# One list of steps for the whole FFN of a Mamba-2 and mixture-of-experts block, ranking first, and the shared layer in two halves

## The chip, the core and the metric

The kernel runs on one core of a Trainium2 chip: TensorE (PE) with its weight loads (PEld), VectorE (DVE), ScalarE (ACT), GpSimd (POOL), and SyncE (SP), which only issues DMAs. Each engine has its own instruction stream, and the streams meet at semaphores. The metric is the device time of one execution in microseconds. Before the change it is 684.5 us, the median of three runs (683.9 to 685.86).

## What is computed

The input is 8 sequences of 1024 tokens of width 128. First an attention-free mixer is added (its norm, projection, causal convolution, scan in chunks, gate and output projection), then a mixture of experts. Only the second half matters here:

```
x = x + layernorm(mixer(layernorm(x)))
xn = layernorm(x)
scores = sigmoid(xn @ gate_W) * route_scale              # 8 experts
top 2 of 8 by score; weights = their scores / their sum   # gate_full, zero elsewhere
h = gelu(xn @ W1[e] + b1[e])                              # 128 -> 64, for every expert e
expert_out = sum over e of gate_full[e] * (h[e] @ W2[e] + b2[e])
shared = gelu(xn @ Ws1 + bs1) @ Ws2 + bs2                 # 128 -> 64 -> 128
x = x + layernorm(expert_out + shared)
```

All in float32. All eight experts are computed for every token; the gate is zero for six of them.

## The kernel before, in words

Tokens are handled in 16 groups of 512 (four tiles of 128), and two groups are a pair: pair i holds the groups g = 2i (q = 0) and 2i + 1 (q = 1). The mixer runs over the eight sequences with an order written out by hand in the lists FIRST and STEPS; a step name and an index say what each engine does at that place, and every engine walks the same list (emit). The last tokens' norm, transposes and logits are left over after the last sequence; they are the calls emit(NSEQ, 0, False, False, n) with n = 2, 3, 4. From there on it is the FFN.

For one group the FFN is, by engine:
- TensorE: five first-layer matmuls with 512 tokens as columns, the shared one first (L1325, 64 outputs) and then one for each pair of experts (L1319, 128 outputs), alternating over the two halves of the tile proj; four second-layer tiles of 128 tokens (second, L1291 and L1292), each of five matmuls that add up in sx_bank (q = 0) or ys_bank (q = 1). A float32 matmul is two instructions in the trace.
- ScalarE: a gelu of each first-layer result, into two buffers exp_bank (L622) or, for the shared one, into hs (L626).
- VectorE: the product of each gelu with its gates (gated, L1085), into the tile named xbc in the trace.
- the last norm: VectorE's statistics on the second-layer result (last_norm, L863 to L876), a chain of 13 small operations on GpSimd (L773 to L808), ScalarE's apply (L597), GpSimd's addition of x (output, L793), SyncE's store (L437).

The gates of a pair come from its scores in stages: VectorE compares all 8 x 8 scores of a token (compare, L1039), GpSimd masks that (keep_earlier, L783), VectorE sums it in two directions (weigh part 0, L1055 and L1056) and makes ranks and weights of it (weigh part 1, L1061 to L1067). TensorE turns the result (turn, L1303), ScalarE copies it (turned, L604), SyncE writes it to memory (gates_out, L410, and waits for that) and reads it back spread over 64 rows per expert (gates_in, two DMAs of 512 KB per group, L420), and for the shared layer as eight rows of hs (shares_in, L427).

Each engine has a function ffn(i) for one pair; the first pair, the last one or two, and on some engines more, are written out, the others are a loop (Fori) with registers for the addresses. On TensorE a second-layer tile of the group before stands behind each expert matmul. On VectorE the statistics of the group two before stand behind the first product of a group, and the two parts of weigh for pair i + 1 behind the first and the second product of group q = 0. TensorE's turn for pair i + 1 stands after group q = 0. SyncE has for a pair: store, shares_in, gates_out, gates_in, store, shares_in, gates_in.

The names that the prediction uses, with the lines of the profile: L1325 shared layer, L1319 expert layer, L1291 and L1292 second layer, L1303 turn, L622 gelu, L1085 product, L863 statistics, L597 apply, L793 output.

Of the kernel before, what the change touches and what calls it, by code (L numbers as in the profile page):

```python
# [5 lines left out]
def ssd_moe_block(nc, dram, out):  # L6
# [7 lines left out]
    ds = bass.ds  # L14
# [32 lines left out]
    with ExitStack() as ctx:  # L47
# [189 lines left out]

        JOBS = [k for what, k in STEPS if what == "job"]
# [74 lines left out]

        NTAP = KC - 1
# [11 lines left out]
        def _(sp):  # L326
# [19 lines left out]
            load(b1[0:HID, NPAIR:NF], dram["bs1"].unsqueeze(1))  # L346
# [83 lines left out]
            def store(i, q):  # L430
                g = i * 2 + q
                sp.wait_ge(S["ob_done"], g + 3)
# [4 lines left out]
                sp.dma_start(out_v[:, ds(g * MT, MT), :], outb[q]).then_inc(stored[q], 16)  # L437

            gates_out(0)
            gates_in(0, 0)  # L440
            shares_in(0, 0)
            gates_in(0, 1)
            shares_in(0, 1)
            emit(NSEQ, 0, False, False, 2)

            def pair(i, first=0, more=True):
                if first != 1 and first != 2:
                    store(i - 2, 1)
                if first != 1:
                    shares_in(i, 1)  # L450
                if more:
                    gates_out(i + 1)
                    gates_in(i + 1, 0)
                if first != 1:
                    store(i - 1, 0)
                if more:
                    shares_in(i + 1, 0)
                    gates_in(i + 1, 1)

            pair(0, 1)  # L460
            pair(1, 2)
            with sp.Fori(2, NP - 1) as i:
                pair(i)
            pair(NP - 1, more=False)
            store(NP - 2, 1)
            store(NP - 1, 0)
            store(NP - 1, 1)
# [7 lines left out]
        def _(act):  # L475
# [116 lines left out]
            def last_norm(g, q):  # L592
                act.wait_ge(S["fout_newton"], (g + 3) * (NEWTON + 1))
                act.wait_ge(S["ob_done"], g + 1)
# [13 lines left out]
            def ffn(i, more=True):  # L608
                for q in range(2):
                    g = i * 2 + q  # L610
                    for n in range(NF):

                        j = (n - 1) % NF
                        if isinstance(i, int) and i == 0 and q and n == NF - 1:
                            emit(NSEQ, 0, False, False, 4)
                            act.wait_ge(S["lg_read"], NM)
                            route_exp(slice(NT - 2 * PT, NT))
                        act.wait_ge(S["f1_done"], g * NF + n + 1)
                        src = proj_bank[(q * NF + n) % 2]
                        if j < NPAIR:  # L620
                            wait(act, "hg_done", g * NPAIR + j - 1)
                            nc.scalar.activation(hbuf[j % 2], src[:, :], ACT.Gelu, bias=b1[:, j:j + 1]  # L622
                                                 ).then_inc(S["gelu_done"], 1)
                        else:
                            wait(act, "fout_done", g - 1)
# [763 lines left out]
```

## Time and profile before

| | |
|---|---|
| median of the runs | 684.5 us |
| the profiled execution | 686.78 us |
| its span on the core | 685.0 us |
| busy over the span: PE, DVE, ACT, POOL | 80%, 65%, 57%, 51% |
| mean granted clock of TensorE | 0.919 |
| instructions | 12632 |

The span is the time from the first to the last record of the core; the execution takes 1.8 us more. In the rows further down a line of the order of time begins with its start and its length in us, then engine, line, operation, the tile written and the tiles read, and the count of instructions merged into it. A bracket at its end tells how long the engine sat idle before it and what released it. The granted clock is a share of TensorE's 2.4 GHz. A matmul's end is modelled and reaches beyond the start of the next one, so starts are what to compare.

### The profile page before, as it was taken

The numbers are of one execution on the slowest core, as the hardware profiler recorded it, in microseconds if no ns is written. First come the engines' busy times: TensorE is split into PE (matmuls) and PEld (weight loads), VectorE is DVE, ScalarE is ACT, GpSimd is POOL, SyncE is SP. The second block draws the span as 40 slices with busy tenths as digits, with TensorE's granted clock in tenths as the row PEclk, the third lists the DMA queues.
The fourth block names the chain that finished last, engine by engine and source line by source line (L and its number), as shares of the span: only waits on it lengthen the run. The fifth ranks groups of instructions, "written<-read, shape, count | busy, mean of one in ns | idle before, by whom it ended". The sixth has DMA issues, their size and how long they took to land.

```text
span 685.0 us, 12632 instructions
## 1 busy us (share of the span) xinstructions
PE 545.3 (80%) x3326; PEld 364.7 (53%) x3358; DVE 445.2 (65%) x1295; ACT 387.9 (57%) x611; POOL 348.7 (51%) x811
## 2 busy tenths in 40 slices
PE   0886588888888988988888896777488998889882
PEld 0656135455555655655555564566164665557552
DVE  5754248797779678877876987556426656656451
ACT  0855548766776687687668776412334443444441
POOL 5850025466576567475575765655322343443445
PEclk9975579999999999999999998866679999999997
DMA  9300000000000000000000000000532544455432
GB/s 254 75 3 5 16 1 2 18 3 16 19 2 17 19 2 15 17 17 17 3 15 17 1 16 15 1 16 16 126 80 66 140 115 109 108 139 151 101 78 62
DMA packets 35863, 32.48 MB, mean 47 GB/s; under 512 B 7035, under 2 KB 25260, under 8 KB 35819
## 3 DMA queue, kind: packets, MB, share of 16 engines
q1 hardware_dynamic: 34571, 31.53, 18.0%
q10 hardware_dynamic: 1248, 0.48, 0.3%
q8 instruction: 14, 0.23, 0.2%
q14 instruction: 30, 0.25, 0.1%
HBM read 23.05 MB, written 4.65 MB: 40 GB/s over the span
## 4 chain that ended last, share of the span: by engine, by line
PE 29%; DVE 27%; issue 17%; POOL 12%; DMA 6%; ACT 5%; SPq 1%; DVEq 1%; POOLq 1%; ACTq 0%
DVE xbc L964 9%; PE proj L1238 7%; PE ys_bank L1220 4%; DVE st L863 4%; DMA LE<-gates 4%; PE tail_bank L1249 3%; DVE LE L952 2%; DVE mv L867 2%; PE ys_bank L1211 2%; PE proj L1319 2%; PE sx_bank L1291 1%; POOL xn_tile L750 1%; PE tail_bank L1176 1%; POOL pn_c L775 1%; POOL pn_b L774 1%
## 5 line engine op out<-in xcount | busy, mean ns | idle before, releaser
L964 DVE SCALAR_TENSOR_TENSOR xbc<-proj,cw,xbc 128x1021 f32<-128x1021 f32 (+2 forms) x90 | 115.2, 1279 | 13.3 <-ACT xbc L533 11.2
L730 POOL TENSOR_TENSOR Xw<-Xdt,dec_all 128x256 f32<-128x256 f32 x56 | 34.4, 614 | 138.6 <-DVE Xdt L945 138.6
L1238 PE MATMUL proj<-xT_all,w_in 128*128 (+1 forms) x180 | 92.7, 639 | 9.8 <-DVE xbc L964 9.1
L1085 DVE TENSOR_TENSOR xbc<-exp_bank,LE 128x512 f32<-128x512 f32 x64 | 43.5, 690 | 76.7 <-ACT exp_bank L622 52.9
L622 ACT ACTIVATE exp_bank<-proj,b 128x512 f32<-128x512 f32 x64 | 42.3, 661 | 82.1 <-PE proj L1319 57.9
L522 ACT ACTIVATE LE<-exp_bank 128x1024 f32<-128x1024 f32 x64 | 65.5, 1024 | 29.1 <-PE exp_bank L1191 28.9
L1319 PE MATMUL proj<-xT_all,w 128*128 (+1 forms) x128 | 71.2, 642 | 0.8 <-ACT exp_bank L622 0.8
L722 POOL TENSOR_TENSOR LE<-LE,xbc 128x512 f32<-128x512 f32 x56 | 71.2, 1272 | 0.0
L533 ACT ACTIVATE xbc<-proj,cb,cw 128x1024 f32<-128x1024 f32 x30 | 36.1, 1204 | 44.1 <-PE proj L1238 44.1
L773 POOL TENSOR_TENSOR pn_a<-nt_y 128x4 f32<-128x4 f32 (+1 forms) x33 | 6.6, 200 | 98.6 <-DVE mhalf L876 91.9
L1220 PE MATMUL ys_bank<-LE,Xdt 128*64 128x128 f32 x512 | 53.1, 292 | 1.6 <-POOL LE L722 1.3
L1238 PEld LDWEIGHTS proj<-xT_all,w_in 128*128 128x128 f32 x180 | 32.3, 199 | 37.2 <-issue 23.6
L945 DVE TENSOR_TENSOR Xdt<-sx_bank,dt_all 128x256 f32<-128x256 f32 x64 | 26.8, 419 | 38.1 <-PE sx_bank L1200 36.1
L972 DVE TENSOR_TENSOR St<-ys_bank,Sd 128x256 f32<-128x256 f32 x48 | 20.2, 422 | 46.3 <-PE ys_bank L1220 37.4
L1211 PE MATMUL ys_bank<-Xw,Btok 128*128 128x256 f32 x112 | 36.8, 411 | 13.2 <-DVE gbuf L978 7.6
L1291 PEld LDWEIGHTS sx_bank<-w,xbc 128*128 128x128 f32 x256 | 35.4, 202 | 21.7 <-issue 21.6
L978 DVE SCALAR_TENSOR_TENSOR gbuf<-xbc,dskip,ys_bank 128x128 f32<-128x128 f32 x128 | 38.3, 340 | 10.2 <-PE ys_bank L1220 10.2
L1220 PE MATMUL ys_bank<-LE,St 128*64 128x128 f32 x448 | 44.6, 278 | 0.0
L952 DVE TENSOR_TENSOR LE<-LE,sx_bank 128x512 f32<-128x512 f32 x64 | 43.4, 678 | 0.0
L1220 PEld LDWEIGHTS ys_bank<-LE,Xdt 128*64 128x64 f32 x512 | 29.5, 140 | 24.2 <-issue 19.0
L1291 PEld LDWEIGHTS ys_bank<-w,xbc 128*128 128x128 f32 x256 | 32.8, 191 | 16.7 <-issue 16.7
L1291 PE MATMUL sx_bank<-w,xbc 128*128 128x128 f32 x256 | 36.0, 286 | 3.0 <-ACT LE L597 3.0
(171 smaller groups left out, 1312.8 us busy)
## 6 DMA issues: line engine op xcount, KB each, us to landing
LE<-gates SPq DMA_DIRECT2D x32, 512.0 KB, 6.2
x_all<-in_u SPq DMA_DIRECT2D x16, 256.0 KB, 5.5
x_all<-on SPq DMA_DIRECT2D x16, 256.0 KB, 2.3
out_dram<-LE SPq DMA_DIRECT2D x16, 256.0 KB, 2.3
csl<-cs_rows SPq DMA_DIRECT2D x48, 4.0 KB
w<-in_W SPq DMA_DIRECT2D x2, 256.0 KB
w_in<-in_in_proj_w ACTq DMA_DIRECT2D x1, 386.0 KB, 4.4
csr<-cs_rows SPq DMA_DIRECT2D x16, 12.0 KB
```

The costliest lines, as they stand in the source:

```text
L522: nc.scalar.activation(LE[:, k % TPS, :, :], exp_bank[:, :, :], ACT.Exp).then_inc(S["exp_done"], 1)
L622: nc.scalar.activation(hbuf[j % 2], src[:, :], ACT.Gelu, bias=b1[:, j:j + 1]).then_inc(S["gelu_done"], 1)
L722: nc.gpsimd.tensor_tensor(e, e, xbc[:, par, NCONV - 1, tile_of(k)].unsqueeze(1) .to_broadcast([P, H, P]), ALU.mult).then_inc(S["ch_done"], 1)
L952: nc.vector.tensor_tensor(m, m, sx_bank[:, 0:P].unsqueeze(1).to_broadcast([P, H, P]), ALU.mult).then_inc(S["m_done"], 1)
L964: nc.vector.scalar_tensor_tensor(y, seq_cols[pair_of(s, JOBS.index(c))][:, 0:SEQ - late], cw[:, c, i:i + 1], y, ALU.mult, ALU.add).then_in ...
L978: last = nc.vector.scalar_tensor_tensor(gbuf[:, c, tile_of(k)], xbc[:, par, c, tile_of(k)], dskip[:, c:c + 1], ys_bank[:, c * P:(c + 1) * ...
L1085: nc.vector.tensor_tensor(hg[q][j], hbuf[j % 2], gb[q][:, j, :], ALU.mult).then_inc(S["hg_done"], 1)
L1211: mm(ys_bank[:, INTER:2 * INTER], Btok[:, k % 2, :], Xw[:, k % 2, :], start=True, stop=True)
L1220: last = mm(ys_bank[a * HD:(a + 1) * HD, c * P:(c + 1) * P], lhs, LE[:, k, 1 - part, h * P:(h + 1) * P], start=(part == 0), stop=(part == ...
L1238: last = mm(seq_pair[pair_of(s, k)][:, m, :], w_in[:, col:col + P], xT_all[:, ds(at, MW)] if not isinstance(at, int) else xT_all[:, at:at ...
L1291: mm(o, hg[q][j][:, tile_of(t)], w2[:, j, :], start=(j == 0), stop=False)
L1319: mm(proj_bank[(q * NF + n) % 2][:, :], w1[:, j * P:(j + 1) * P], src, start=True, stop=True).then_inc(S["f1_done"], 1)
```

## The change

All five engines now walk one list, PAIR, once for each i from 0 to 8, written out without loops. An entry is a step, the pair it works on (relative to i), and where needed the group q and a number. Each engine takes the entries that concern it. The ranking of pair i + 1 (reduce, weigh) stands first. The leftover steps of the mixer are the entries tail 2, 3 and 4, done at i = 0.

```
+        PAIR = [
+            ('reduce', 1), ('tail', 0, 2), ('weigh', 1), ('gates', 0, 1), ('tail', 0, 3), ('newton', -1, 0),
+            ('first', 0, 0, 0), ('second', -1, 1, 0), ('second', -1, 1, 1),
+            ('first', 0, 0, 1),
+            ('first', 0, 0, 2), ('second', -1, 1, 2), ('apply', -1, 0), ('gated', 0, 0, 0),
+            ('first', 0, 0, 3), ('output', -1, 0), ('store', -1, 0), ('gated', 0, 0, 1), ('gated', 0, 0, 2),
+            ('first', 0, 0, 4), ('second', -1, 1, 3), ('stats', -1, 1), ('newton', -1, 1),
+            ('first', 0, 1, 0), ('turn', 1), ('gates_out', 1), ('gated', 0, 0, 3), ('gates', 1, 0), ('shares', 0, 1),
...
+            ('first', 0, 1, 3), ('gated', 0, 1, 0), ('compare', 2), ('apply', -1, 1), ('second', 0, 0, 0),
+            ('gated', 0, 1, 1), ('output', -1, 1), ('tail', 0, 4), ('store', -1, 1),
+            ('first', 0, 1, 4), ('gated', 0, 1, 2), ('second', 0, 0, 1), ('shares', 1, 0), ('keep', 2),
+            ('gated', 0, 1, 3), ('second', 0, 0, 2), ('scores', 0), ('second', 0, 0, 3), ('stats', 0, 0),
+        ]
```

The first layer on TensorE, with a semaphore instruction (settle) ahead of each; the shared one is two matmuls of 256 tokens whose outputs lie in rows 0 to 63 and 64 to 127 of the same columns. ScalarE's shared gelu becomes two of 256 columns, and the shared bias is loaded for both halves of the rows:

```
+            def first(g, q, n):
+                j = (n - 1) % NF
+                wait(pe, "gelu_done", g * NF + n - 1)
+                settle(pe)
+                bank = proj_bank[(q * NF + n) % 2]
+                if j < NPAIR:
...
+                else:
+                    for a in range(2):
+                        at = g * MW + a * MW // 2
...
+                        last = mm(bank[a * HID:(a + 1) * HID, 0:MW // 2], w1[:, NPAIR * P:], src, start=True, stop=True)
...
-                            nc.scalar.activation(hs[0:HID, q, :], src[0:HID, :], ACT.Gelu, bias=b1[0:HID, j:j + 1]
+                    for a in range(2):
+                        last = nc.scalar.activation(hs[0:HID, q, a * MW // 2:(a + 1) * MW // 2],
+                                                    src[a * HID:(a + 1) * HID, 0:MW // 2], ACT.Gelu,
+                                                    bias=b1[a * HID:(a + 1) * HID, j:j + 1])
```

keep_earlier(i) no longer waits for the whole ranking of the pair before, only for its two reductions:

```
-                wait(pool, "weighed", i * WEIGH)
+                wait(pool, "weighed", (i - 1) * WEIGH + 2)
```

TensorE at the start of the FFN, before and then after: the turn of the first ranking, the first pair's first layer, and the leftover transposes (into tail_bank) and logits (into bt_bank). The first pair has no second layer of a group before it.

```order
L1303 MATMUL bt_bank<-ident,xbc 64x128
L1325 MATMUL proj<-xT_all,w 64x512
L1319 MATMUL proj<-xT_all,w 128x512 x4
L1303 MATMUL bt_bank<-ident,xbc 64x128
L1268 MATMUL tail_bank<-ident,xn_tile 128x128 x4
L1275 MATMUL bt_bank<-w_gate,stage 128x8 x4
L1325 MATMUL proj<-xT_all,w 64x512
```

```order
L1323 MATMUL bt_bank<-ident,xbc 64x128
L1270 MATMUL tail_bank<-ident,xn_tile 128x128 x4
L1277 MATMUL bt_bank<-w_gate,stage 128x8 x4
L1297 MATMUL proj<-xT_all,w 64x256 x2
L1292 MATMUL proj<-xT_all,w 128x512 x4
L1297 MATMUL proj<-xT_all,w 64x256 x2
L1323 MATMUL bt_bank<-ident,xbc 64x128
L1292 MATMUL proj<-xT_all,w 128x512 x3
```

The leftover transposes and logits moved ahead of the first layer of the first pair, and the second turn moved from behind four expert matmuls to behind the second shared layer.

TensorE in a middle pair. Before, the end of group q = 0 and the start of q = 1; after, a whole q = 0 and the first layer of q = 1 (L1313 and L1314 are the second layer, L1292 an expert matmul, L1297 the shared one).

```order
L1291 MATMUL ys_bank<-w,xbc 128x128 x4
L1292 MATMUL ys_bank<-w,hs 128x128
L1301 ISA
L1303 MATMUL bt_bank<-ident,xbc 64x128
L198 ISA
L1325 ISA
L1325 MATMUL proj<-xT_all,w 64x512
L1319 MATMUL proj<-xT_all,w 128x512
L1285 REGISTER_ALU
L1288 ISA
L1291 MATMUL sx_bank<-w,xbc 128x128 x4
L1292 MATMUL sx_bank<-w,hs 128x128
```

```order
L1297 MATMUL proj<-xT_all,w 64x256 x2
L1313 MATMUL ys_bank<-w,xbc 128x128 x4
L1314 MATMUL ys_bank<-w,hs 128x128
L1313 MATMUL ys_bank<-w,xbc 128x128 x4
L1314 MATMUL ys_bank<-w,hs 128x128
L1292 MATMUL proj<-xT_all,w 128x512 x2
L1313 MATMUL ys_bank<-w,xbc 128x128 x4
L1314 MATMUL ys_bank<-w,hs 128x128
L1292 MATMUL proj<-xT_all,w 128x512 x2
L1313 MATMUL ys_bank<-w,xbc 128x128 x4
L1314 MATMUL ys_bank<-w,hs 128x128
L1297 MATMUL proj<-xT_all,w 64x256 x2
```

The strict alternation of one expert matmul and one second-layer tile is gone; second-layer tiles now come in twos or behind two matmuls, and the turn follows the second shared layer instead of preceding it.

VectorE around the ranking, before and after (L1085 and L1097 are products, L863 and L875 statistics, L1055 to L1067 and L1067 to L1079 the ranking):

```order
L1085 TENSOR_TENSOR xbc<-exp_bank,LE 128x512
L1055 TENSOR_REDUCE xbc<-xbc 128x64
L1056 TENSOR_REDUCE xbc<-xbc 128x64
L863 BN_STATS st<-sx_bank 128x6 x4
L867 BN_AGGR mv<-st 128x2 x4
L870 TENSOR_SCALAR nmean<-mv 128x4
L871 TENSOR_SCALAR veps<-mv 128x4
L874 TENSOR_SCALAR nt_a<-veps 128x4
L875 TENSOR_SCALAR nt_y<-nt_a 128x4
L876 TENSOR_SCALAR mhalf<-veps 128x4
L1085 TENSOR_TENSOR xbc<-exp_bank,LE 128x512
L1061 TENSOR_TENSOR xbc<-xbc 128x64
```

```order
L888 TENSOR_SCALAR mhalf<-veps 128x4
L1067 TENSOR_REDUCE xbc<-xbc 128x64
L1068 TENSOR_REDUCE xbc<-xbc 128x64
L1073 TENSOR_TENSOR xbc<-xbc 128x64
L1074 TENSOR_TENSOR xbc<-xbc,rank 128x64
L1075 SCALAR_TENSOR_TENSOR xbc<-xbc,scored 128x64
L1076 TENSOR_REDUCE gtot<-xbc 128x8
L1077 RECIPROCAL gtot<-gtot 128x8
L1079 TENSOR_TENSOR xbc<-xbc,gtot 128x2x4x8
L1097 TENSOR_TENSOR xbc<-exp_bank,LE 128x512 x3
L875 BN_STATS st<-ys_bank 128x6 x4
L879 BN_AGGR mv<-st 128x2 x4
```

The ranking is one block behind the statistics of the group before and ahead of three products in a row; the statistics of the other group stand between the third and the fourth product.

On ScalarE the apply of one group stands behind the second expert gelu of q = 0 and that of the other ahead of the last gelu of q = 1; before, each stood at a group's end. On GpSimd an iteration is chain, output, chain, output, keep_earlier; before, the loop had keep_earlier, chain, output, chain, output, with each output that of a group before the chain ahead of it. At the end of the program GpSimd had both chains' work before the last two outputs, and now has output 14 between chain 14 and chain 15. On SyncE a pair is now: gates_in (q = 1), store, gates_out, gates_in (q = 0), shares_in, store, shares_in.

## Rows read from the trace of the kernel before

**Rows 1.** Stage windows: start:end, length, busy us and count (PE, PEld, DVE, ACT, POOL), clock, DMA
```profile
478.60:514.40 35.80, 23.92 (x87) 13.91 (x87) 11.71 (x45) 13.51 (x25) 11.11 (x36) 0.71 0.43 99
537.80:646.20 108.40, 97.25 (x507) 64.20 (x506) 65.45 (x216) 47.96 (x95) 46.51 (x147) 0.97 0.47 118
```

**Rows 2.** Order of time, TensorE: shared layers of pairs 2 and 7, a turn
```profile
537.79 1.07 PE L1325 MATMUL proj<-xT_all,w 128*64 x2
...
548.46 0.27 PE L1303 MATMUL bt_bank<-ident,xbc 128*64 128x128 f32 x1 [1.18 <-DVE xbc L1067]
...
548.89 1.07 PE L1325 MATMUL proj<-xT_all,w 128*64 x2 [0.16 <-issue]
...
646.17 1.07 PE L1325 MATMUL proj<-xT_all,w 128*64 128x512 f32 x2
```

**Rows 3.** Order of time: two expert matmuls, a second-layer tile between them
```profile
642.12 1.02 PE L1319 MATMUL proj<-xT_all,w 128*128 x2
...
644.10 1.02 PE L1319 MATMUL proj<-xT_all,w 128*128 x2
```

**Rows 4.** Order of time: the way of the gates from the ranking to the product
```profile
548.05 0.27 DVE L1067 TENSOR_TENSOR xbc<-xbc,gtot 128x64 f32<-128x64 f32 x1
...
548.85 0.27 ACT L604 ACTIVATE LE<-bt_bank 64x128 f32<-64x128 f32 x1 [1.43 <-PE bt_bank L1303]
...
553.30 0.57 SPq L410 DMA_DIRECT2D gates<-LE  x1
...
555.50 1.50 SPq L420 DMA_DIRECT2D LE<-gates  x2
...
562.93 0.69 DVE L1085 TENSOR_TENSOR xbc<-exp_bank,LE 128x512 f32<-128x512 f32 x1 [3.33 <-DMA LE<-gates]
```

**Rows 5.** Order of time, VectorE: reductions and start of the rank chain
```profile
541.68 0.68 DVE L1055 TENSOR_REDUCE xbc<-xbc 128x64 f32<-128x512 f32 x1
...
542.39 1.08 DVE L1056 TENSOR_REDUCE xbc<-xbc 128x64 f32<-128x512 f32 x1
...
546.65 0.21 DVE L1061 TENSOR_TENSOR xbc<-xbc 128x64 f32<-128x64 f32 x1
```

**Rows 6.** Order of time, mixer: matmuls whose outputs lie in two halves
```profile
470.03 0.44 PE L1220 MATMUL ys_bank<-LE,Xdt 128*64 128x128 f32 x4 [1.34 <-POOL LE L722]
...
470.71 0.42 PE L1220 MATMUL ys_bank<-LE,St 128*64 128x128 f32 x4
```

**Rows 7.** Order of time: statistics of a group, gelu and product, the group's apply
```profile
640.43 0.88 DVE L863 BATCH_NORM_STATS2 st<-ys_bank 128x6 f32<-128x128 f32 x4
...
645.24 0.66 ACT L622 ACTIVATE exp_bank<-proj,b 128x512 f32<-128x512 f32 x1 [1.31 <-PE proj L1319]
...
645.93 0.69 DVE L1085 TENSOR_TENSOR xbc<-exp_bank,LE 128x512 f32<-128x512 f32 x1 [1.28 <-ACT exp_bank L622]
...
646.37 1.50 ACT L597 ACTIVATE LE<-ys_bank,shift,rst 128x128 f32<-128x128 f32 x4 [0.47 <-POOL shift L808]
```

**Rows 8.** Order of time: start of the FFN
```profile
486.23 1.26 POOL L783 TENSOR_TENSOR xbc<-xbc,earlier 128x512 f32<-128x512 f32 x1
...
493.72 0.39 PE L1303 MATMUL bt_bank<-ident,xbc 128*64 128x128 f32 x1 [8.22 <-DVE xbc L1067]
...
495.95 1.09 PE L1268 MATMUL tail_bank<-ident,xn_tile 128*128 128x128 f32 x4 [1.83 <-ACT on L561]
...
499.97 1.94 PE L1325 MATMUL proj<-xT_all,w 128*64 128x512 f32 x2 [0.38 <-ACT logits L575]
...
514.39 1.07 PE L1325 MATMUL proj<-xT_all,w 128*64 x2
```

**Rows 9.** Order of time: last tile's last matmuls, GpSimd's last output
```profile
672.70 0.39 PE L1292 MATMUL ys_bank<-w,hs 128*128 128x128 f32 x2
...
680.83 1.26 POOL L793 TENSOR_TENSOR LE<-LE,x_all 128x512 f32<-128x512 f32 x1 [0.28 <-ACT LE L597]
```

**Rows 10.** DMA queues, 537.8 to 646.2: packets, MB, share of 16 engines
```profile
q14 instruction: 1, 0.01, 0.0%
```

More of the change, by code:

```diff
@@ L312, in held_by, with pair_steps, run_pairs, g_of @@
             return (s - 1, NJOB - 2 if isinstance(s, int) and s == 0 else NJOB - 1)
+        READY = {"compare": 2, "keep": 2, "reduce": 1, "weigh": 1, "turn": 1, "gates_out": 1}
+        def pair_steps(i):
+            for what, ahead, *at in PAIR:
+                p = i + ahead
+                if not 0 <= p < NP:
+                    continue
+                if what in ("tail", "scores") and i:
+                    continue
+                if p < READY.get(what, 1 - at[0] if what in ("gates", "shares") else 0):
+                    continue
+                yield what, p, at[0] if at else 0, at[1] if len(at) > 1 else 0
+        LEAD = max(max(0, -step[1]) for step in PAIR)
+        def run_pairs(pair):
+            for i in range(NP + LEAD):
+                pair(i)
+        def g_of(p, q):
+            return p * 2 + q
         NTAP = KC - 1
@@ L437, in store, with pair @@
                 sp.dma_start(out_v[:, ds(g * MT, MT), :], outb[q]).then_inc(stored[q], 16)
+            def pair(i):
+                for what, p, q, k in pair_steps(i):
+                    if what == "tail":
+                        emit(NSEQ, 0, False, False, q)
+                    elif what == "gates_out":
+                        gates_out(p)
+                    elif what == "gates":
+                        gates_in(p, q)
+                    elif what == "shares":
+                        shares_in(p, q)
+                    elif what == "store":
+                        store(p, q)
             gates_out(0)
+            sp.wait_ge(S["c_done"], NT)
             gates_in(0, 0)
             shares_in(0, 0)
[L442 to L467, printed above, removed]
+            run_pairs(pair)
             for q in range(2):
@@ L635, in _, with pair @@
-            ffn(0)
-            with act.Fori(1, NP - 1) as i:
-                ffn(i)
-            ffn(NP - 1, False)
-            last_norm(NM - 2, 0)
-            last_norm(NM - 1, 1)
+            def pair(i):
+                for what, p, q, k in pair_steps(i):
+                    if what == "tail":
+                        emit(NSEQ, 0, False, False, q)
+                    elif what == "scores":
+                        act.wait_ge(S["lg_read"], NM)
+                        route_exp(slice(NT - 2 * PT, NT))
+                    elif what == "first":
+                        gelu(g_of(p, q), q, k)
+                    elif what == "apply":
+                        apply(g_of(p, q), q)
+                    elif what == "turn":
+                        turned(p)
@@ L643, in _ @@
+            run_pairs(pair)
         @block.gpsimd
@@ L1294, in second, with turn, pair @@
                     last.then_inc(S["fout_done"], 1)
+            def turn(i):
+                pe.wait_ge(S["weighed"], (i + 1) * WEIGH)
+                wait(pe, "gt_done", i)
+                settle(pe)
+                nc.tensor.transpose(gt_bank, shares, ident[:, :]).then_inc(S["gtt_done"], 1)
+            def pair(i):
+                for what, p, q, k in pair_steps(i):
+                    if what == "tail":
+                        emit(NSEQ, 0, False, False, q)
+                    elif what == "first":
+                        first(g_of(p, q), q, k)
+                    elif what == "second":
+                        second(p, q, k)
+                    elif what == "turn":
+                        turn(p)
+                if isinstance(i, int) and i == 0:
+                    pe.wait_ge(S["lg_read"], NM)
@@ L1335, in _ @@
-            ffn(0)
-            with pe.Fori(1, NP - 1) as i:
-                ffn(i)
-            ffn(NP - 1, False)
-            for t in range(MT):
-                second(NP - 1, 1, t)
+            run_pairs(pair)
 def kernel(**inputs):
```

198 lines of the change are left out of this document (69 added, 129 removed).

## The prediction

> **What bounds the kernel now.** I read the page for the share of each stage, then the stage windows, the order of time for two pairs, and the waits of the last stage. The change starts at about 478.6 us; what lies before it is the same in both kernels, so the question is how long the last 206 us become. In five looped pairs TensorE is busy 97.25 of 108.4 us at a clock of 0.97 [rows 1]: nearly, but not quite, the bound. A pair takes (646.17 - 537.79) / 5 = 21.7 us [rows 2]. Its matmuls need less. One first-layer matmul and one second-layer tile together take 644.10 - 642.12 = 1.98 us [rows 3], eight of them 15.8; two shared layers at 0.86 (two instructions, 0.43 apart) make 1.7, the turn of the ranking 0.43 [rows 2]: 17.9 us. So some 3.8 us of each pair are waits.
>
> Where they come from is a circle through the ranking. The reader is to see this in [rows 4]: the ranking of the next pair ends on VectorE at 548.3, is turned by TensorE, copied by ScalarE by 549.1, and then its way out to memory is only issued at 553.30, because SyncE's queue has a store and a load of shares ahead of it. The gates come back by an issue at 555.50, and the next pair's first product, at 562.93, has waited 3.33 us for them. The same kind of product was at 541.07, as the start of the pair's ranking shows (its reductions follow at 541.68 [rows 5]), so that circle closes in 21.9 us, which is the pair's time. Behind it the ScalarE gelus wait for hidden buffers, and TensorE for the gelus.
>
> **The change, part by part.** Call T the start of a pair's first shared matmul.
>
> *Ranking first.* The two reductions (0.68 + 1.08) and the rank chain (546.65 to 548.3, 1.7) [rows 4, 5] now stand as one block of 3.5 us ahead of the pair's first product. The block needs nothing of its own pair. The turn stands after the second shared matmul, at about T + 9. ScalarE then has it by T + 10.5; on SyncE only a store stands ahead of it, whose output is ready by T + 9.5. Two us for out and 7.4 for in, as in [rows 4] (553.30 to 555.50 to 562.93), bring the gates to T + 20.5. They are used at next T + 6.1. With a pair of 18 us that is T + 24: 3.6 us to spare. The gate circle is gone. The other half of the gates is issued after next T + 1.9, is there by T + 9.3 and used at T + 12.5.
>
> *What is late next.* Two circles come close together. First TensorE: 15.8 + 0.43 + two shared layers. A shared layer is now four instructions of 256 columns, in two halves of the array. Sixteen 128-column instructions in such halves stand in groups of four 0.22 us apart [rows 6] (470.03 to 470.71 is three groups); one after the other they would take twice that. So four of 256 columns take 0.45, and two layers 0.9, where 1.7 was: 17.1 us. Each first-layer matmul gets a semaphore instruction more, and five now follow another one directly, where they wait for the gelu two before: from a matmul's start to its gelu's are 645.24 - 644.10 = 1.14 us, the gelu lasts 0.66 [rows 3, 7]: two take some 1.85 us, against 1.72 of matmul. I add 0.5. That makes 17.6.
>
> Second, the two normalizations. From stats to apply are 646.37 - 640.43 = 5.9 us (VectorE, then the chain on GpSimd), the apply is 1.5, the gelu queued behind it 0.66 to 0.69, its product 0.69, and right behind that product stands the stats of the other group [rows 7]. Twice (5.9 + 1.5 + 0.7 + 0.7) is 17.6 as well: in the new list the apply stands before a gelu and the stats behind a product in both halves, so this is a true circle. It is priced at 17.2 with the overlap of ScalarE instructions. Two circles that touch cost each other something: I take 18.0 for a pair, with ends of 17.2 (the longer of them alone, no bubble) and 19.5 (17.6, and one apply of 1.5 us plus 0.4 late in front of a gelu that TensorE wants).
>
> ScalarE's shared gelu becomes two of 256 columns. Between 0.27 for 128 columns [rows 4] and 0.66 for 512 [rows 7] lies 0.4 for each, so some 0.15 us more per group. ScalarE has about 10.5 us of work in a pair; that hides it. The second load of the shared bias lies in the first microseconds. DMA carries 2.5 MB in a pair, as before, in 18 instead of 22 us.
>
> *The start.* Before, the first pair's matmuls ran ahead, then TensorE waited 8.22 us for the second ranking, and the transposes of the last tokens but one came at 495.95 and the second shared matmul at 499.97 [rows 8]. Now the transposes come first. Their input is there when GpSimd turns to the comparison at 486.23; the same 4.0 us later, at 490.2, the first pair begins. Its TensorE work until the second pair: shared layer 0.9 and two matmuls of 1.7 at the low clock (the stage has 0.71 [rows 1]), two of 0.86, shared layer 0.5, turn 0.4, three matmuls 2.6, one tile 1.1, last transposes and logits 2.5, a matmul 0.9, three tiles 3.3; 17.3 in all, so 507.5. Before, that point was 514.39 [rows 8]. This term is the least certain: it would be 3 us less if the early part ran at full clock and 4 more if the low clock stayed through it.
>
> *The end.* The seventh further pair has no ranking: 17.3. The last four tiles (1.1 each) start about 0.5 behind, for the last product. From the last tile to the end of the span before, 685.0 - 673.1 = 11.9 us [rows 9]. In the new list GpSimd takes the output of group 14 ahead of the chain of group 15. That output is ready 0.5 + 5.9 + 1.5 + 1.3 = 9.3 us after the last tiles' T, the chain could have begun at 7.2; so 2.1 more, 14.0.
>
> **Sum.** 507.5 + 6 x 18.0 + 17.3 + 0.5 + 4.4 + 14.0 = 651.7 us of span, against 685.0: 33.3 less. Of it 6.9 come from the start, about 27 from the pairs, and 2 are given back at the end. The profiled execution took 686.78 (1.8 outside its span), 2.3 above the median of 684.5. So 684.5 - 33.3 = 651.2; I say 651.5.
>
> **Rivals.**
> *The gates are still late.* If the way in takes 3.6 us more than the row, because it now meets stores and the other half's load in a denser stream, each further microsecond is one of the pair. For it: [rows 4] is one landing among transfers that share engines. Against it: less than half of their time is in use. Two us past the slack make 7 x 2 = 14: 665.
> *The normalization circle is longer.* GpSimd takes outputs and the comparison between its chains, and each delay of 1 us counts in full. At 19.2 a pair the time is 651.5 + 7 x 1.2 = 660.
> *The halves don't overlap.* Then the shared layer costs 0.43 more, 14 times on the path: 657.5. [rows 6] speak against it.
> *Slower: instructions arrive late.* The loop becomes straight code: each of four engines now reads seven more pairs. In the looped stretch one instruction packet was moved in 108 us [rows 10]; TensorE's pair has some 200 instructions with weight loads. If a fetch had to queue behind gates on the same DMA engines, it could take what the gates take, 6 to 7 us, once in each pair on one or the other engine. It decides from 33.3 / 8 = 4.2 us per pair: at 6.5 us it is 651.5 + 8 x 6.5 = 703.5, slower. Against it: the straight code at the start of this stage shows every long wait with a named releaser.
> The Trainium skill (Runtime: NRT & Kernel Launch, Instruction fetch mechanics) says that each engine streams its code in blocks of 16 KiB ahead of need, mostly hidden, and that taken branches are what stalls. By it this rival is worth nothing. That the loop moved one packet only shows that its branches cost no block; no row shows a stream during the gates' transfers.
> *No change in time*: the waits move but a pair stays at 21.7. That needs a wait of 3.7 us that I have not seen.
>
> **How the numbers follow.** Main case 0.62 (645 to 657), normalization circle 0.15, late gates 0.08, halves alone 0.05, small fetch stalls of 1 to 3 us per pair 0.04 (660 to 675), large ones 0.04, no change 0.02. What can be told from no change is 0.3%, 2 us. Faster is 0.94, same 0.02, slower 0.04. A range of 8 in 10 takes the main case with a little on its fast side and nearly all of the next three: 643 to 666.
>
> **What would show it.** Right: shared layers of successive pairs some 18 us apart, no product waiting for the gates, the ranking's block ahead of the first product, the two halves' four instructions within 0.5 to 0.6 us, the first shared layer at about 490, and applies that start 5.9 us after stats. Wrong: a product released by DMA in each pair (late gates), TensorE waits of "issue" without partner in all engines (fetch), a shared layer of 1 us, or a pair above 19 us.

## The result, and the profile after

The changed kernel takes 664.4 us (median of 4 runs, 661.89 to 666.69), against 685.18 (4 runs, 683.9 to 686.12) for the kernel before: 0.9685 of its time, 95% interval 0.9651 to 0.9718. The forecast was 651.5. The direction and most of the mechanism came out. Of the 33 us forecast, 20.8 arrived; the time is 12.9 above the forecast (the kernel before is itself 0.7 higher here than the 684.5 that the forecast started from).

Head of the page of the changed kernel: busy time, share of the span and instructions.

```profile
span 664.6 us, 12174 instructions
PE 532.6 (80%) x3390; PEld 362.9 (55%) x3390; DVE 445.0 (67%) x1295; ACT 392.6 (59%) x627; POOL 350.5 (53%) x811
```

**The start** of the changed kernel, in order of time, against [rows 8]: turn of the first ranking, leftover transposes, first half of the first shared layer, and the first shared layer of pair 1.

```profile
477.26 0.39 PE L1323 MATMUL bt_bank<-ident,xbc 128*64 128x128 f32 x1 [0.31 <-issue]
...
484.93 1.11 PE L1270 MATMUL tail_bank<-ident,xn_tile 128*128 128x128 f32 x4 [7.27 <-POOL xn_tile L780]
...
488.53 0.70 PE L1297 MATMUL proj<-xT_all,w 128*64 128x256 f32 x2
...
507.01 0.65 PE L1297 MATMUL proj<-xT_all,w 128*64 128x256 f32 x4
```

Where 514.39 stood before, 507.01 stands now. The 8.22 us wait for the second ranking is gone; in its place TensorE waits 7.27 us for the input of the transposes, ahead of the first pair and not behind it. Counted from the turn of the first ranking, which came 1.4 us earlier in this execution (477.26 against 478.68), the stretch fell from 35.7 to 29.75 us: 6.0 of the 7.4 us are the change's.

**The pairs** of the changed kernel: windows from each pair's first shared matmul to the next. Columns as in [rows 1]; the last three are clock, DMA share and GB/s.

```profile
507.00:525.40 18.40, 18.05 (x106) 12.34 (x105) 13.02 (x45) 11.36 (x22) 7.55 (x28) 1.00 0.48 123
525.40:546.60 21.20, 19.40 (x106) 14.02 (x105) 13.28 (x44) 10.15 (x21) 9.70 (x30) 0.92 0.52 127
546.60:566.40 19.80, 17.85 (x108) 12.40 (x106) 13.10 (x44) 10.15 (x21) 9.43 (x30) 1.00 0.57 135
566.40:588.10 21.70, 19.44 (x108) 14.04 (x107) 13.06 (x44) 10.15 (x21) 9.40 (x30) 0.92 0.54 128
588.10:607.60 19.50, 17.77 (x107) 12.36 (x106) 13.03 (x44) 10.15 (x21) 9.35 (x30) 1.00 0.55 139
607.60:627.00 19.40, 17.82 (x108) 12.41 (x107) 12.54 (x43) 10.15 (x21) 9.26 (x30) 1.00 0.58 139
```

The forecast had 18.0 in every row. Only the first pair comes near it. The others are 1.4 to 3.7 us longer. In the three of them with the clock at 1.00 TensorE is busy for about 17.8 us, so 1.6 to 2.0 us of each are idle; the two rows at clock 0.92 lose some more besides. What TensorE waited for stands in the waits of the same stretch, 507 to 627 (engine, line, what it waited for: us in total, times, longest):

```profile
DVE xbc L1097 <- ACT exp_bank L637: 32.2, 18, 2.9
...
PE ys_bank L1313 <- DMA hs<-gates: 9.0, 5, 2.2
```

The second row is the only wait of more than 0.2 us that TensorE itself has here. L1313 is the second layer, and `hs<-gates` is the load of the eight share rows behind the shared layer's hidden rows, 16 KB. No row says that a product waited for the gates (`LE<-gates`): the way back of the gates, the late point of [rows 4], is covered as forecast. The chain of waits of the changed kernel over 538 to 560 tells how the small load comes to be late:

```profile
539.20 0.28 ACT LE L626
...
539.56 1.77 DMA gates<-LE
...
541.49 0.58 SPq L462
...
542.12 0.60 SPq L462
...
542.86 6.10 DMA hs<-gates
...
549.20 1.13 PE ys_bank L1313 x8
```

And the same place in order of time: SyncE's issues, and TensorE from one turn (L1323) to the next.

```profile
538.11 0.30 PE L1323 MATMUL bt_bank<-ident,xbc 128*64 128x128 f32 x1
...
541.49 1.24 SPq L462 DMA_DIRECT2D LE<-gates  x2
...
542.86 0.40 SPq L469 DMA_DIRECT2D hs<-gates  x1
...
549.20 1.13 PE L1313 MATMUL ys_bank<-w,xbc 128*128 128x128 f32 x8 [1.90 <-DMA hs<-gates]
...
557.85 0.30 PE L1323 MATMUL bt_bank<-ident,xbc 128*64 128x128 f32 x1
```

The share rows can leave memory as soon as the ranking is out, at 541.4. But SyncE issues the two gate loads of 512 KB first, and the 16 KB behind them need 6.10 us (5.7 to 6.4 in the six pairs), about what the gate loads need themselves (the page gives 6.3 us to landing for these). The second layer could have taken the shares 9.2 us after the turn (549.20 less the wait of 1.90) and got them after 11. It waits for them ahead of its first matmul, though only the last matmul of a tile (L1314) reads them. So a new circle closes: turn at 538.11, shares landed at 548.96, then four tiles, four expert matmuls and a shared layer, next turn at 557.85. That is 19.74 us, and pair 546.65 to 566.40 is 19.75. In two pairs something is added to it. TensorE in order of time:

```profile
527.83 1.53 PE L1313 MATMUL ys_bank<-w,xbc 128*128 128x128 f32 x8 [1.75 <-DMA hs<-gates]
...
529.58 1.92 PE L1313 MATMUL ys_bank<-w,xbc 128*128 128x128 f32 x8
...
531.71 0.65 PE L1292 MATMUL proj<-xT_all,w 128*128 128x512 f32 x1
...
569.25 1.95 PE L1313 MATMUL ys_bank<-w,xbc 128*128 128x128 f32 x8 [2.20 <-DMA hs<-gates]
```

Here the two tiles behind the wait take 531.71 - 527.83 = 3.9 us, where after the wait at 549.20 they take 2.3 (the next expert matmul stands at 551.51). The second group of eight takes 1.92 instead of 1.06. In the second pair, at 569.25, it is the first group of eight that is slow: 1.95 us where the one at 549.20 took 1.13. These are the pairs with a clock of 0.92: TensorE fell from its 2.4 GHz level to that of 1.2 for part of them.

**The end** of the changed kernel, against [rows 9]: the last four tiles, output of group 14, GpSimd's chain of group 15 (its first and last step), last output.

```profile
646.22 1.13 PE L1313 MATMUL ys_bank<-w,xbc 128*128 128x128 f32 x8
...
650.53 0.39 PE L1314 MATMUL ys_bank<-w,hs 128*128 128x128 f32 x2
...
653.97 1.26 POOL L825 TENSOR_TENSOR LE<-LE,x_all 128x512 f32<-128x512 f32 x1 [1.70 <-ACT LE L652]
655.19 0.20 POOL L803 TENSOR_TENSOR pn_a<-nt_y 128x4 f32<-128x4 f32 x1
...
658.53 0.20 POOL L836 TENSOR_TENSOR shift<-nmean,rst 128x4 f32<-128x4 f32 x1
...
660.44 1.26 POOL L825 TENSOR_TENSOR LE<-LE,x_all 128x512 f32<-128x512 f32 x1 [1.70 <-ACT LE L652]
```

From the last tile (650.92) to the end of the span are 13.7 us, 14.0 in the forecast and 11.9 before. GpSimd indeed does output 14 first and the chain behind it.

### The profile page after: what moved, and what is told of

Its sections match the earlier page's. It is cut to its first block, busy times and chain, and to the rows that moved or that the text cites. A ratio compares the mean times of both kernels' runs of the same rounds, so it can differ in the third digit from the quotient of the medians.

```text
span 664.6 us, 12174 instructions
## 1 busy us (share of the span) xinstructions
PE 532.6 (80%) x3390; PEld 362.9 (55%) x3390; DVE 445.0 (67%) x1295; ACT 392.6 (59%) x627; POOL 350.5 (53%) x811
## 3 DMA queue, kind: packets, MB, share of 16 engines
q1 hardware_dynamic: 34651, 31.53, 18.5%
## 4 chain that ended last, share of the span: by engine, by line
PE 36%; DVE 25%; issue 13%; POOL 10%; DMA 9%; ACT 5%; SPq 2%; DVEq 1%; POOLq 1%; ACTq 0%
DVE xbc L976 9%; PE proj L1240 7%; DMA hs<-gates 5%; PE proj L1292 5%; PE ys_bank L1222 4%; PE ys_bank L1313 4%; DVE st L875 4%; DVE LE L964 3%; PE tail_bank L1251 2%; PE ys_bank L1213 2%; DVE mv L879 2%; DMA gates<-LE 2%; POOL xn_tile L780 2%; PE tail_bank L1178 1%; SPq L462 1%
## 5 line engine op out<-in xcount | busy, mean ns | idle before, releaser
L1097 DVE TENSOR_TENSOR xbc<-exp_bank,LE 128x512 f32<-128x512 f32 x64 | 42.7, 687 | 48.5 <-ACT exp_bank L637 47.7
L1292 PE MATMUL proj<-xT_all,w 128*128 128x512 f32 x128 | 65.4, 625 | 0.4
L1313 PEld LDWEIGHTS ys_bank<-w,xbc 128*128 128x128 f32 x256 | 34.8, 205 | 20.3 <-issue 20.2
L1313 PE MATMUL ys_bank<-w,xbc 128*128 128x128 f32 x256 | 37.1, 292 | 10.6 <-DMA hs<-gates 10.6
L825 POOL TENSOR_TENSOR LE<-LE,x_all 128x512 f32<-128x512 f32 x16 | 20.3, 1270 | 36.8 <-ACT LE L652 36.8
```

The source lines that it names most:

```text
L1097: nc.vector.tensor_tensor(hg[q][j], hbuf[j % 2], gb[q][:, j, :], ALU.mult).then_inc(S["hg_done"], 1)
L1292: last = mm(bank[:, :], w1[:, j * P:(j + 1) * P], src, start=True, stop=True)
L1313: mm(o, hg[q][j][:, tile_of(t)], w2[:, j, :], start=(j == 0), stop=False)
```

## The experiments

Each median is of that kernel's runs, each ratio is to the kernel before on the same chip. Experiments 1, 2 (first kernel), 3 (first) and 5 ran on one chip, 2 (second), 4, 6 and 7 on another, 3 (second) and 8 on a third. The kernel before had medians of 685.8, 685.7 and 684.8 us on them, so between chips a difference of 1 us says nothing.

### 1. The shares load ahead of the gate loads

The theory: the missing time is the place of one small load in SyncE's queue, and the clock that goes with the wait. The rivals: a denser stream lets all loads land later, or ScalarE and VectorE hold the pair up whatever the load does. One exchange in the list of steps decides:

```diff
-            ..., ('gated', 0, 0, 3), ('gates', 1, 0), ('shares', 0, 1),
+            ..., ('gated', 0, 0, 3), ('shares', 0, 1), ('gates', 1, 0),
```

> The new list with two neighbours exchanged on SyncE: the load of the shares of group q = 1 (16 KB) is issued ahead of the two gate loads (1 MB) instead of behind them. Theory (the shares load waits behind the gate loads): it lands some 2 us after its issue, TensorE no longer waits for it at the start of a pair, the low clock behind that wait goes too, a pair falls from 20.0 to 17.5 to 17.9 us and the time from 664 to 650 to 654. Rival (the normalization circle sets the pair): TensorE waits for a product or a gelu in its place, the pair stays above 19 us, the time above 659. Rival (the load is late because it is issued late): it comes only 1.4 us earlier, the wait shrinks by that, 657 or so.

Measured: 652.56 us (651.04 to 653.37), 0.9515 [0.9487, 0.9544]; span 650.9. Windows by pair of this kernel, two of the five that are alike:

```profile
525.70:543.50 17.80, 17.75 (x107) 12.39 (x105) 12.83 (x44) 10.09 (x21) 9.47 (x30) 1.00 0.60 149
543.50:561.30 17.80, 17.75 (x107) 12.38 (x105) 12.83 (x44) 10.09 (x21) 9.46 (x30) 1.00 0.62 154
```

In order of time, the two issues in their new order, and a shared layer with what follows it:

```profile
561.36 0.65 PE L1297 MATMUL proj<-xT_all,w 128*64 128x256 f32 x4
561.94 0.71 PE L1313 MATMUL ys_bank<-w,xbc 128*128 128x128 f32 x4
...
574.22 0.27 SPq L469 DMA_DIRECT2D hs<-gates  x1
574.60 1.24 SPq L462 DMA_DIRECT2D LE<-gates  x2
```

The wait for the shares is gone from the table of waits, the clock is 1.00 in every pair, and the pairs are 17.81 us apart (561.36 to 579.16) with TensorE busy 17.75 of 17.80: TensorE is a bound. The theory holds and both rivals fall, though DMA now has a share of 0.62 instead of 0.57. The forecast's sum is met within 0.8 us of span (below). The load is also issued 1.2 us earlier after the turn now (574.22 - 570.62 = 3.60 us against 542.86 - 538.11 = 4.75); that alone would leave 0.4 to 1.0 us of the waits of 1.5 to 2.2, and none is left.

### 2. The new list with the shared layer whole

What do the halves bring? The shared layer again as one 512-token matmul and one gelu, with the list as the change has it, and (as the next kernel) with experiment 1's exchange. The edit is the same in both:

```diff
-                    for a in range(2):
-                        at = g * MW + a * MW // 2
-                        ...
-                        last = mm(bank[a * HID:(a + 1) * HID, 0:MW // 2], w1[:, NPAIR * P:], src, start=True, stop=True)
+                    at = g * MW
+                    ...
+                    last = mm(bank[0:HID, :], w1[:, NPAIR * P:], src, start=True, stop=True)
```

> The new list as it is, but the shared layer in one matmul of 512 tokens and one gelu as before. Theory (halves run side by side, and the way from the turn of one pair through gates, shares and TensorE to the next turn sets the pair): of the two shared layers one lies on that way, 0.43 us a pair, so 3 us slower than the new kernel, 667. If both lie on the path: 671. Rival (halves don't overlap, or the layer is covered): 664.

Measured: 664.89 us (664.13 to 665.21), 0.9697 [0.9671, 0.9722]: no different from the changed kernel. In the waits of 507 to 627:

```profile
PE ys_bank L1309 <- DMA hs<-gates: 3.8, 3, 1.4
...
PE ys_bank L1309 <- ACT hs L641: 1.8, 2, 0.9
```

TensorE comes later to a load that is late anyway: the wait shrinks from 9.0 us to 3.8, or 5.6 with the two waits at the same place that the profile puts down to ScalarE. The pair stays about 19.6 (19.35 to 19.94), and the clock reads 1.00 in every pair. As the change was made, its second half gave nothing that these runs can tell; the 3 us that I had expected did not come.

> The new list with the shares load ahead of the gate loads, and the shared layer in one matmul of 512 tokens. In the fixed kernel TensorE is busy 17.76 of 17.81 us of a pair. Theory (TensorE's work is now the bound, and the halves save what overlaps): 0.43 twice a pair, eight pairs, so 6 to 7 us slower than the fixed kernel's 652.6, that is 659. Rival (something else is as near, or the halves save nothing): within 2 us of 652.6.

Measured: 658.56 us (657.38 to 659.71), 0.9613 [0.9559, 0.9666]: 6.0 more than experiment 1. Its shared layers, in order of time (TensorE, then the gelu of successive pairs):

```profile
563.14 1.07 PE L1293 MATMUL proj<-xT_all,w 128*64 128x512 f32 x2
...
564.25 0.68 ACT L641 ACTIVATE hs<-proj,b 64x512 f32<-64x512 f32 x1 [2.01 <-PE proj L1293]
...
582.70 0.68 ACT L641 ACTIVATE hs<-proj,b 64x512 f32<-64x512 f32 x1 [2.00 <-PE proj L1293]
```

A pair takes 18.45 us, 0.64 more, with TensorE busy throughout. The whole layer holds TensorE for 1.00 us (563.14 to the next tile at 564.14), the halves for 0.58 (561.36 to 561.94 above). That would be 0.84 us in a pair; 0.20 goes back behind the second layer, where three expert matmuls in a row take 3.00 us with the halves and 2.80 without. With TensorE as the bound, the halves are worth 0.64 us a pair: 4.4 us between the two profiled spans (655.3 and 650.9), 6.0 between the medians, which are of two chips.

### 3. The halves alone, in the old kernel

The old kernel gets the shared layer in halves and nothing else of the change. TensorE's pair loop is written out for them here (the other engines keep theirs), so a second kernel has only that:

```diff
-            with pe.Fori(1, NP - 1) as i:
+            for i in range(1, NP - 1):
```

> [...] Theory (the way of the gates sets the pair in the old kernel): at most 2 us faster, 683 to 685. Rival (TensorE's work sets it): 0.43 x 14 = 6 us faster, 679. Rival (written-out code arrives late): slower than 685.

Measured, halves and loop written out: 687.12 us (10 runs, 685.69 to 688.82), 1.0022 [1.0003, 1.0041].

> The old kernel with TensorE's loop over pairs written out and nothing else. With it the kernel with halves alone (687.1, ratio 1.0022) can be split into its two parts. Theory (written-out code costs nothing, and halves gain nothing while the way of the gates sets the pair): both about 0, so 684.5 to 687. Rival (written-out TensorE code costs the halves' gain of 6 us): 690 or more. Rival (the gelu in two parts costs in the old kernel's chain): 683 to 685, the halves then cost 2 or 3.

Measured, loop written out alone: 687.78 us (12 runs, 684.75 to 690.2), 1.0033 [1.0009, 1.0057]. So the halves give nothing that can be told in the old kernel, where by [rows 4] the ranking's circle set the pair, and written-out TensorE code costs 2 us or so there, at the edge of what these runs can tell.

### 4. The unrolled code

The kernel with the whole shared layer and the exchange (experiment 2's second), with pairs 2 to 5 as a loop on every engine:

```diff
+            for i in range(2):
+                pair(i)
+            with eng.Fori(2, NP - 2) as i:
+                pair(i)
+            for i in range(NP - 2, NP + LEAD):
```

> The kernel before this one in the call, with pairs 2 to 5 as a loop on every engine instead of written out. Theory (written-out code costs nothing by itself; the order of steps is the whole change): within 2 us of that kernel. Rival (streams of code compete with the gates' transfers, or loop registers cost more): 3 us or more faster, or slower.

Measured: 656.89 us (656.32 to 657.71), 0.958 [0.9528, 0.9632], 1.7 below its straight twin and with an interval that overlaps it. A pair is 18.54 us (gelus at 546.12 and 564.66). The two profiled spans go the other way (655.8 rolled, 655.3 straight). Straight code for these four pairs costs at most some 2 us in all, which ends the rival of late instructions at 6.5 us per pair. The instruction packets say the same, of the changed kernel over 507 to 627 (compare [rows 10]):

```profile
q8 instruction: 5, 0.08, 0.3%
q14 instruction: 7, 0.06, 0.2%
```

Twelve packets in 120 us, and no stall in the waits beside them. The Trainium skill (Runtime: NRT & Kernel Launch, Instruction fetch mechanics) has the blocks streamed mostly hidden. Hidden they are, to within the 2 us.

### 5. The ranking late again

Experiment 1, with the ranking's reductions behind the first product and its chain behind the second, as the old kernel had them:

```diff
-            ('reduce', 1), ('tail', 0, 2), ('weigh', 1), ('gates', 0, 1), ...
+            ('tail', 0, 2), ('gates', 0, 1), ...
-            ..., ('gated', 0, 0, 0),
-            ('first', 0, 0, 3), ..., ('gated', 0, 0, 1), ('gated', 0, 0, 2),
+            ..., ('gated', 0, 0, 0), ('reduce', 1),
+            ('first', 0, 0, 3), ..., ('gated', 0, 0, 1), ('weigh', 1), ('gated', 0, 0, 2),
```

> As the first kernel of this call, but the two parts of the ranking stand behind the first and the second product of the pair, as in the old kernel; TensorE's turn keeps its new place. Theory (what removed the gate circle is the free way on SyncE and the turn, not the ranking at the head): within 3 us of the first kernel of this call. Rival (ranking first is what counts): the turn comes late, a wait of TensorE for it appears, 1 us or more a pair, 7 us or more slower than that kernel.

Measured: 663.93 us (662.52 to 664.54), 0.968 [0.9653, 0.9707]: 11.4 above experiment 1. I had expected no more than 3; the rival came, with its wait at the turn. One pair in order of time:

```profile
555.95 1.26 POOL L825 TENSOR_TENSOR LE<-LE,x_all 128x512 f32<-128x512 f32 x1 [1.70 <-ACT LE L652]
556.07 1.22 DVE L1074 TENSOR_TENSOR xbc<-xbc,rank 128x64 f32<-128x64 f32 x1
...
556.73 0.65 PE L1297 MATMUL proj<-xT_all,w 128*64 128x256 f32 x4
...
558.49 0.27 PE L1323 MATMUL bt_bank<-ident,xbc 128*64 128x128 f32 x1 [1.11 <-DVE xbc L1079]
...
562.11 1.26 ACT L637 ACTIVATE exp_bank<-proj,b 128x512 f32<-128x512 f32 x2 [1.67 <-DVE xbc L1097]
...
562.16 1.13 PE L1313 MATMUL sx_bank<-w,xbc 128*128 128x128 f32 x8 [0.48 <-DVE xbc L1097]
```

Three and a half us of VectorE work between the products make what follows them late: the turn comes 1.76 us after the shared layer's start instead of 0.58, a gelu waits 1.67 for the product that frees its buffer, and a tile waits 0.48 for its product. 1.2 and 0.5 make most of the pair's 19.6 against 17.8. I had looked only at whether the gates would still be in time. They are, as no product waits for them; the ranking's place is paid for on VectorE's own queue.

A good part of that price is a collision, though. The second step of the rank chain (L1074) takes 1.22 us here and 0.23 in experiment 1. It starts while GpSimd's output (555.95 to 557.21) runs and ends 0.08 us after it, and so in five of the six pairs (in the first one the step behind it took 1.33). Without that us the ranking would have been ready at 557.34, where the shared layer ends, and the turn's wait of 1.11 us would be nearly gone. How much of the 11.4 us would stay with the ranking late and clear of GpSimd's output, no run shows.

### 6. The ranking and the turn late

If the loss in experiment 5 is the turn's wait, a later turn must give part of it back. Beside the edit of 5, the turn and its transfers go behind the third first-layer matmul of q = 1:

```diff
-            ('first', 0, 1, 0), ('turn', 1), ('gates_out', 1), ('gated', 0, 0, 3), ...
+            ('first', 0, 1, 0), ('gated', 0, 0, 3),
-            ('first', 0, 1, 2),
+            ('first', 0, 1, 2), ('turn', 1), ('gates_out', 1), ('shares', 0, 1), ('gates', 1, 0),
```

> The fixed list with the ranking behind the first two products, as in the kernel that took 663.9 us, and also the turn with its way out three first-layer matmuls later. There the turn stood on TensorE 1.2 us waiting for the ranking. Theory (that wait at the turn is the whole price of a late ranking): TensorE doesn't wait for it, and the gates still come in time or 1.5 us late, so 653 to 660. Rival (a late ranking costs because it delays products and gelus): still 662 to 665.

Measured: 666.39 us (665.84 to 669.17), 0.9735 [0.9677, 0.9792]: no better, and above both forecasts. One row of its waits (507 to 627) and one in order of time:

```profile
DVE xbc L1097 <- DMA LE<-gates: 16.3, 5, 4.2
```

```profile
554.04 0.69 DVE L1097 TENSOR_TENSOR xbc<-exp_bank,LE 128x512 f32<-128x512 f32 x1 [4.15 <-DMA LE<-gates]
```

The turn no longer waits, but now the gates do come late: the circle of [rows 4] is closed again, at 19.9 to 20.7 us (19.1 in the first pair). Between the early place and this one the slack of the gates is used up. So this kernel can't tell what the turn's wait alone was worth: it traded that wait for another. "Ranking first" is of use twice: for the products behind it, and to let the turn stand early. An early ranking with a late turn was not tried.

### 7. The end

Experiment 1, and in the last iteration GpSimd takes the chain of group 15 ahead of the output of group 14, the old kernel's order there:

```diff
+                if i == NP and what == "output" and at[0] == 0:
+                    held = (what, p, 0, 0)
+                    continue
...
+                if i == NP and what == "newton" and at[0] == 1:
+                    yield held
```

> The fixed list, and in the last iteration GpSimd takes the chain of group 15 ahead of the output of group 14. Theory: the chain starts when its statistics are ready and not behind the output, 1.5 to 2.1 us earlier, so 650.5 to 651. Rival (output 14 and its store then end last): no gain.

Measured: 651.1 us (650.64 to 653.42), 0.951 [0.9455, 0.9564]. GpSimd's first step of the chain, ScalarE's last apply and the last output of this kernel:

```profile
639.18 0.20 POOL L808 TENSOR_TENSOR pn_a<-nt_y 128x4 f32<-128x4 f32 x1 [1.20 <-issue]
...
642.76 1.50 ACT L657 ACTIVATE LE<-ys_bank,shift,rst 128x128 f32<-128x128 f32 x4 [3.23 <-POOL shift L841]
...
644.47 1.26 POOL L830 TENSOR_TENSOR LE<-LE,x_all 128x512 f32<-128x512 f32 x1 [0.28 <-ACT LE L657]
```

In experiment 1 the chain begins at 641.43 and the last output at 646.68, 2.2 us later. But 0.9 of that lies before the end: the last tile ended at 637.17 there and at 636.25 here. From the last tile to the end of the span are 12.35 us against 13.73, so 1.4 are won, of the 2 that the forecast gave back. The medians differ by 1.5, less than their intervals can tell.

### 8. Without the extra semaphore instruction

The kernel of 7 without the semaphore instruction ahead of each first-layer matmul:

```diff
-                settle(pe)
```

> The kernel that took 651.1 us, without the semaphore instruction ahead of each first-layer matmul (it guards nothing; ten of them in a pair of a stream that is busy all the time). Theory (each costs TensorE's stream some 0.05 us, since TensorE is the bound): 10 x 0.05 x 8 = 4 us faster, 647. Rival (the queue hides it): within 1 us of 651.

Measured: 650.48 us (5 runs, 648.81 to 651.18), 0.9494 [0.9463, 0.9525]. The pair is 17.74 instead of 17.80 (TensorE's shared layers at 541.52 and 559.26), 0.4 us over the seven pairs; the 4 us of the theory did not come, and the rival's forecast did. This kernel has the lowest median of those tried, 13.9 us under the changed one, 11.8 of it from the exchange of experiment 1; the step from experiment 7 can't be told from none.

## Why the prediction was right, and where it fell short

The sum, against the traces of the changed kernel and of experiment 1, in us:

| term | forecast | changed kernel | with the exchange |
|---|---|---|---|
| shared layer of pair 1 starts | 507.5 | 507.01 | 507.34 |
| six pairs | 108.0 | 119.96 | 107.44 |
| seventh, to the last tiles | 17.8 | 19.25 | 17.69 |
| last four tiles | 4.4 | 4.70 | 4.70 |
| to the end of the span | 14.0 | 13.68 | 13.73 |
| span | 651.7 | 664.6 | 650.9 |

**The step that failed.** "On SyncE only a store stands ahead of it", and then "Two us for out and 7.4 for in", which "bring the gates to T + 20.5": I followed the gates' way out and in, and stopped. The gates are not all that comes back. The shares load follows them in the same list, right behind both gate loads, and it has the earlier reader: the second layer, 9.2 us after the turn had it not had to wait, against the gates' first product 15 us after it (553.32). The order of the steps was in the change; the price, some 6 us behind 1 MB, could be read from the gates' rows. The load was never priced. With the load exchanged and nothing else, the wait and the low clock in the pairs are gone and the span is within 0.8 us of the sum; that shows this to be the cause.

**What it cost.** Direct waits are 9.0 us in five pairs and 1.5 in the seventh; in the two pairs at clock 0.92 the surplus over 17.8 is 3.4 and 3.9 us, of which the waits explain 1.75 and 2.20, so 3.3 more go to the clock. Together 13.8, against the 14.1 by which the rows of the pairs differ between the changed kernel and the one with the exchange. The other executions had spans of 663.2, 661.4 and 659.8 us, clocks of 0.928 to 0.929 and not 0.926: they probably lost less to the clock, but have no trace of their own.

**The Trainium skill** (DMA: Bandwidth & Descriptors, Queues, rings and completion order) says that on each DMA engine the descriptors of a queue are consumed in ring order. The 6.10 us of 16 KB agree with it, and by it the load should have been weighed by what stood ahead of it and not by its size. No run issued it from another queue, so whether the order in the ring or the shared DMA engines held it up stays open; the exchange works by either.

**Step by step.**
- *Gates circle gone*: right. No product waited for them in the changed kernel.
- *TensorE as one of two circles, 17.6*: right in kind and nearly in size; 17.81 in experiment 1. The halves took 0.26 more than their 0.9, and the 0.5 for semaphore instructions and gelus was too much: 0.06 and 0.20 are seen (experiments 8 and 2). The 18.0 for two circles that touch was 0.2 too much.
- *Normalization circle, 17.2 to 17.6*: it stands right beside TensorE. In experiment 1 its steps follow each other without a gap: stats 561.50, apply 567.54, product 569.63, stats 570.24, apply 576.52, product 578.61, stats 579.27. That is 17.77 us, the pair's own time. The first way from stats to apply is 6.0 us and the second 6.3, against 5.9. TensorE waits for none of it, but making TensorE's own work shorter would probably gain little from there; in the kernel with the whole layer (18.45) VectorE's stats wait for TensorE again, 2.8 us in nine times. The 19.2 of the rival did not come.
- *Halves*: right on the sizes, 0.58 for a layer (0.45, "within 0.5 to 0.6"), against 1.00 whole (0.86); 0.64 us per pair where 0.8 was forecast. In the changed kernel this hid behind the shares.
- *Start*: right by luck, as two errors cancel. The shared layer began at 488.53, not 490.2. Of that, 1.4 us is the part before the FFN, which ran ahead in this execution (turn at 477.26 against 478.68). I had called it the same in both kernels; the first shared layer of the other kernels with the new list stands anywhere from 486.98 to 489.70, so this much comes and goes with the execution. The stretch to pair 1 took 18.5 and not 17.3.
- *End*: right, 1.8 us given back (13.68 against 11.9), and 1.4 to be had again (experiment 7).
- *Rivals*: late gates did not occur, late instructions are excluded by experiment 4. "A product released by DMA in each pair" stood in the text as the sign of being wrong; the sign came in a neighbour's form, a tile released by DMA in each pair. "A pair above 19 us" came outright, with 19.4 to 21.7.
- *Range*: 664.4 lies inside 643 to 666, but above the main case (645 to 657). The range reached that far for a longer normalization circle and for late gates, and neither came. That it took in the price of a load that was not in the text is luck.

A miss of the study too: I had thought the ranking's place mattered only through the gates. Experiment 5 shows that the late place costs 11 us once the shares are in time, part of it by the collision with GpSimd's output, and experiment 2 that the halves are worth 4 to 6 then and nothing before.

## What to carry to other kernels

When steps are reordered, list every transfer that hangs on the moved one, with the time of its first reader, and issue them in the order of their readers, small ones first: 16 KB behind 1 MB cost 12 us of a gain of 33, and one exchange in a table got it back. Two improvements on the same bound hide each other, so a part that measures nothing (the halves) is to be tried again once the wait that covers it is gone. A wait on the bounding engine is to be counted with the clock that it may cost. And when a step moves, look at what runs beside it in its new place, not only at what it waits for.

## What the runs showed of the hardware

- TensorE waits of 1.75 and 2.20 us were followed by tiles at near half speed (1.92 for 1.06 us), while one of 1.90 us was not: the length of the wait alone does not tell. With waits of at most 1.4 us for the shares (experiment 2), and in the pairs of experiment 1 without any, the clock stayed at 1.00.
- A VectorE step of 128x64 on two operands took 1.22 us instead of 0.23 in each of five pairs in which it started during a GpSimd addition of 128x512, and ended 0.08 us behind it (experiment 5).
- A 16 KB load took 6.10 us from its issue behind two loads of 512 KB; the 32 KB transfer of the gates, issued 2.2 us behind a store of 256 KB, took 1.77.
- Four 256-column matmuls in two halves of the array took 0.58 us to the next instruction, two 512-column ones into one half 1.00.
